# A graph layout stage: roots first, three of seven row scalings on ScalarE, PSUM banks in turn

**Profile.** How to read it: one execution, slowest core, us unless ns; L and a number is a source line. 1 busy time by engine, 2 the same in 40 slices (tenths; PEclk the granted TensorE clock), 3 DMA queues, 4 the chain that set the end, 5 groups by cost and what they waited for, 6 DMA issues and landing times. The chain is left out here.

```text
span 6276.4 us, 89530 instructions
## 1 busy us (share of the span) xinstructions
PE 4241.8 (68%) x16383; PEld 3301.4 (53%) x16384; DVE 3314.8 (53%) x6619; ACT 645.2 (10%) x1572; POOL 4285.4 (68%) x4440
## 2 busy tenths in 40 slices
PE   0255565556655686666666666667789999999926
PEld 0143444444444464444444444445678888888825
DVE  4666665566565565566666666667812222222236
ACT  2000000000000010000000000000532222222214
POOL 6477777777777725777777777774057777777752
PEclk6577778787778788777778788778679999999968
DMA  3333333333333333333333333333532222222259
GB/s 123 112 110 105 106 106 106 106 106 107 106 106 114 106 98 107 108 108 107 108 107 107 107 108 107 107 106 108 164 109 52 68 69 67 68 60 76 60 180 353
DMA packets 372233, 679.83 MB, mean 108 GB/s; under 512 B 99269, under 2 KB 242428, under 8 KB 370409
## 3 DMA queue, kind: packets, MB, share of 16 engines
q0 software_dynamic: 190912, 424.12, 24.9%
q1 hardware_dynamic: 156658, 216.62, 10.2%
q10 hardware_dynamic: 24278, 35.42, 1.6%
HBM read 544.27 MB, written 133.16 MB: 108 GB/s over the span
## 5 line engine op out<-in xcount | busy, mean ns | idle before, releaser
L1020 POOL DMA_INDIRECT v_got<-rows,gnn_idx x1544 | 1459.8, 945 | 608.7 <-issue 470.3
L1020 POOL DMA_INDIRECT u_got<-rows,gnn_idx x1544 | 1490.9, 966 | 470.4 <-issue 470.4
L1541 PE MATMUL ps<-u_got,u_hot 128*128 x3328 | 1151.9, 508 | 799.1 <-issue 366.0
L1254 PE MATMUL ps<-v_got,v_hot 128*128 x3328 | 1139.4, 505 | 673.4 <-DVE Z L1224 336.2
L1541 PEld LDWEIGHTS ps<-u_got,u_hot 128*128 128x128 f32 x3328 | 802.2, 252 | 1143.2 <-issue 1003.3
L2020 POOL DMA_INDIRECT a_got<-rows,ffn_idx x1122 | 1079.5, 962 | 341.9 <-issue 341.9
L1254 PEld LDWEIGHTS ps<-v_got,v_hot 128*128 128x128 f32 x3328 | 800.8, 251 | 942.4 <-issue 803.3
L1350 DVE TENSOR_TENSOR Z<-Z,ps 128x256 f32 x1664 | 698.8, 420 | 784.1 <-PE ps L1541 602.5
L1224 DVE TENSOR_TENSOR Z<-Z,ps 128x256 f32 x1664 | 698.8, 420 | 714.3 <-PE ps L1254 532.7
L2123 PE MATMUL ps<-a_xt,a_w 128*128 128x256 f32 x3136 | 703.3, 380 | 8.7 <-DMA a_b2r<-in_L_ffn_b 8.7
L2134 PE MATMUL ps<-a_w,a_hid 128*128 128x256 f32 x3136 | 700.8, 379 | 0.0
(11 more groups left out here) (408 smaller groups left out, 2859.2 us busy)
## 6 DMA issues: line engine op xcount, KB each, us to landing
made<-a_y SPq DMA_DIRECT2D x49, 1024.0 KB, 4.6
g_y<-made SPq DMA_DIRECT2D x49, 1024.0 KB, 14.7
u_got<-rows ACTq DMA_DIRECT2D x1728, 1.0 KB
v_got<-rows ACTq DMA_DIRECT2D x1728, 1.0 KB
u_got<-rows,gnn_idx POOLq DMA_INDIRECT x1544
v_got<-rows,gnn_idx POOLq DMA_INDIRECT x1544
u_got<-rows SPq DMA_DIRECT2D x1344, 1.0 KB
v_got<-rows SPq DMA_DIRECT2D x1344, 1.0 KB
```

The costliest lines, as they stand in the source:

```text
L1020: nc.gpsimd.indirect_dma_start(out=got[:, g % SLOTS * QT + j, :], out_offset=None, in_=table, in_offset=bass.IndirectOffsetOnAxis(ap=idx[: ...
L1254: m = nc.tensor.matmul(part[:, s % 2, j, :], hot[:, s % 4, j, :], got[:, bass.ds(slots[j], 1), :], start=True, stop=True)
L1541: m = nc.tensor.matmul(part[:, k % 2, j, :], hot[:, k % 4, j, :], got[:, bass.ds(slots[j], 1), :], start=True, stop=True)
```

**Old kernel.**

| what | value |
|---|---|
| median of 3 runs | 6293.95 us (6281.04 to 6295.19) |
| the profiled execution's own time | 6278.15 us |
| span of the profile | 6276.4 us |
| mean granted TensorE clock | 0.817 |
| busy: PE, DVE, ACT, POOL | 68%, 53%, 10%, 68% |
| the stage that is changed, first to last VectorE instruction | 194.2 to 289.2 us |
| table stores of that stage, first issue; DMA engines idle again | 219.7 us; before 260 us |
| gathers of that stage, first to last on GpSimd | 208.1 to 243.3 us |

**Reference program.**

```python
x, src, dst          # 12500 x 256; 200000 edges, sorted by dst
def gcn_conv(x, W, b, src, dst, num_nodes):
    src = concatenate([src, arange(num_nodes)])
    dst = concatenate([dst, arange(num_nodes)])
    deg = segment_sum(ones_like(dst), dst)
    dinv = where(deg > 0, rsqrt(deg), 0.0)
    norm = dinv[src] * dinv[dst]
    out = segment_sum((x @ W)[src] * norm[:, None], dst)
    return out + b
h = gcn_conv(layernorm(x), W1, b1, ...); h = gcn_conv(h, W2, b2, ...)
x = x + batch_norm(h, gamma, beta)
x = x + expert_mixture(layernorm(x), ...)
```

**Change tried.** The degrees' roots move from behind the window work to the start of the VectorE program, and the first scaling of x (group 0) follows them directly; groups 2, 4 and 6 stay where the scalings were. Groups 1, 3 and 5 are scaled by ScalarE, one window at a time. The stores are issued in the order 0, 1, 3, 5, 2, 4, 6. The pieces use two pairs of PSUM banks in turn. In the blocks, ScalarE casts the sources and copies out the turned sources; VectorE does the same for the targets; the casts run up to four blocks ahead, and the two halves of a turned block lie in different banks.

```diff
+TURNS = 4
+BY_ACT = (1, 3, 5)
+BY_DVE = (0, 2, 4, 6)
+STORE_ORDER = (0, 1, 3, 5, 2, 4, 6)
-        back_f = sb("back_f", [P, 2, 2, P])
-        turned = ps[:, 4:6, 0:2 * P].rearrange("p s (f q) -> p s f q", q=P)
+        back_f = sb("back_f", [P, TURNS, 2, P])
+        turned = ps[:, 4:8, 0:P].rearrange("p (f s) q -> p s f q", f=2)
 # sync
-                for g in range(GROUPS):
-                    sp.wait_ge(s_z, g + 1)
+                for g in STORE_ORDER:
+                    if g in BY_ACT:
+                        sp.wait_ge(s_z_act, BY_ACT.index(g) + 1)
+                    else:
+                        sp.wait_ge(s_z, BY_DVE.index(g) + 1)
                     sp.dma_start(node_rows(table, g * GW, GW), group(Z, g)).then_inc(s_t, 16)
 # scalar
                 take_root(nc, act, both[:, :, :], root[:, :, :], s_ask, s_root, 1)
+                act.wait_ge(s_scale, 1)
+                for g in BY_ACT:
+                    for w in range(g * GW, (g + 1) * GW):
+                        m = nc.scalar.activation(Z[:, w, :], Z[:, w, :], ACT.Copy, scale=rstd[:, w:w + 1])
+                    m.then_inc(s_z_act, 1)
+                act.wait_ge(s_src, 32)
+
+                def source(b):
+                    nc.scalar.copy(back_f[:, b % TURNS, 0, :], got_src[:, b, :]).then_inc(s_bf_act, 1)
+                for b in range(TURNS):
+                    source(b)
+                for b in range(blocks):
+                    act.wait_ge(s_tr, b + 1)
+                    nc.scalar.copy(idx[:, b * P:(b + 1) * P], turned[:, b % 2, 0, :]).then_inc(s_out_act, 1)
+                    if b + TURNS < blocks:
+                        source(b + TURNS)
 # vector
                 v.memset(got_src[:, whole_blocks, :], 0).then_inc(s_blank, 1)
+                (the roots, moved here from below: seven VectorE steps and ScalarE's square root)
+                dve.sem_inc(s_scale)
+                scale_rows(nc, Z, rstd, s_z, BY_DVE[0])
                 me.did(v.memset(zero_r[:, :], 0.0))
...
-                for g in range(GROUPS):
+                for g in BY_DVE[1:]:
                     scale_rows(nc, Z, rstd, s_z, g)
                 for q in range(ntb // chunk):
                     at = slice(q * chunk, (q + 1) * chunk)
                     dve.wait_ge(s_rowd, q + 1)
-                    (reads ps banks 3 and 2)
+                    (reads ps banks 3 + q % 2 * 4 and 2 + q % 2 * 4)
...
-                dve.wait_ge(s_src, 32)
                 dve.wait_ge(s_got, 16 * blocks)
+
+                def node(b):
+                    v.tensor_scalar(back_f[:, b % TURNS, 1, :], got_dst[:, b, :], node_c[:, b:b + 1], None,
+                                    ALU.subtract).then_inc(s_bf, 1)
+                for b in range(TURNS):
+                    node(b)
                 for b in range(blocks):
-                    if b >= 2:
-                        dve.wait_ge(s_tr, b - 1)
-                    v.tensor_copy(back_f[:, b % 2, 0, :], got_src[:, b, :])
-                    v.tensor_scalar(back_f[:, b % 2, 1, :], got_dst[:, b, :], node_c[:, b:b + 1], None,
-                                    ALU.subtract).then_inc(s_bf, 1)
                     dve.wait_ge(s_tr, b + 1)
-                    v.tensor_copy(idx[:, b * P:(b + 1) * P], turned[:, b % 2, 0, :])
                     v.tensor_copy(lo_f[:, b * P:(b + 1) * P], turned[:, b % 2, 1, :]).then_inc(s_out, 1)
+                    if b + TURNS < blocks:
+                        node(b + TURNS)
 # tensor
-                    if q:
-                        pe.wait_ge(s_win, q)
+                    if q >= 2:
+                        pe.wait_ge(s_win, q - 1)
...
+                pe.wait_ge(s_win, ntb // chunk)
                 for b in range(blocks):
+                    pe.wait_ge(s_bf_act, b + 1)
                     pe.wait_ge(s_bf, b + 1)
                     if b >= 2:
+                        pe.wait_ge(s_out_act, b - 1)
                         pe.wait_ge(s_out, b - 1)
                     for f in range(2):
-                        m = nc.tensor.transpose(turned[:, b % 2, f, :], back_f[:, b % 2, f, :], c["ident"][:, :])
+                        m = nc.tensor.transpose(turned[:, b % 2, f, :], back_f[:, b % TURNS, f, :], c["ident"][:, :])
                     m.then_inc(s_tr, 1)
```

More of the change, by code:

```diff
@@ L831, in lay_out @@
         lone_t = sb("lone_t", [LONE_ROUNDS, P], I32)
+        s_scale, s_z_act, s_bf_act, s_out_act = (sem(x) for x in ("scale", "z_act", "bf_act", "out_act"))
         s_lone, s_begin, s_kept = (sem(x) for x in ("lone", "begin", "kept"))
@@ L873, in _ @@
                 v.memset(got_src[:, whole_blocks, :], 0).then_inc(s_blank, 1)
+                me.did(v.tensor_scalar(both[:, 0, :], deg[:, :], 1.0, None, ALU.add))
+                me.link(v.tensor_scalar(both[:, 1, :], rstd[:, :], 1.0 / D, EPS, ALU.mult, ALU.add))
+                inverse_root(nc, dve, me, both[:, :, :], root[:, :, :], inv[:, :, :], s_ask, s_root, 1)
+                me.did(v.tensor_copy(dinv[:, :], both[:, 0, :]))
+                me.link(v.tensor_tensor(rstd[:, :], both[:, 0, :], both[:, 1, :], ALU.mult))
+                dve.sem_inc(s_scale)
+                scale_rows(nc, Z, rstd, s_z, BY_DVE[0])
                 me.did(v.memset(zero_r[:, :], 0.0))
@@ L924, in _ @@
                     dve.wait_ge(s_rowd, q + 1)
-                    me.did(v.tensor_scalar(win_row[:, at], ps[QUADRANT:QUADRANT + 1, 3, 0:chunk], float(NW - 1), None, ALU.min))
-                    me.link(v.tensor_tensor(row_of[:, :], ps[0:1, 2, 0:chunk], step_f[0:1, at], ALU.add))
+                    me.did(v.tensor_scalar(win_row[:, at], ps[QUADRANT:QUADRANT + 1, 3 + q % 2 * 4, 0:chunk], float(NW - 1), None, ALU.min))
+                    me.link(v.tensor_tensor(row_of[:, :], ps[0:1, 2 + q % 2 * 4, 0:chunk], step_f[0:1, at], ALU.add))
                     dve.sem_inc(s_win)
@@ L966, in _ @@
                     at = slice(q * chunk, (q + 1) * chunk)
-                    if q:
-                        pe.wait_ge(s_win, q)
-                    nc.tensor.matmul(ps[:, 3, 0:chunk], c["ones"][0:NW, :], after[0:NW, at], start=True, stop=True)
-                    nc.tensor.matmul(ps[0:1, 2, 0:chunk], down[0:NW, 1:2], after[0:NW, at], start=True,
+                    if q >= 2:
+                        pe.wait_ge(s_win, q - 1)
+                    nc.tensor.matmul(ps[:, 3 + q % 2 * 4, 0:chunk], c["ones"][0:NW, :], after[0:NW, at], start=True, stop=True)
+                    nc.tensor.matmul(ps[0:1, 2 + q % 2 * 4, 0:chunk], down[0:NW, 1:2], after[0:NW, at], start=True,
                                      stop=True).then_inc(s_rowd, 1)
```

**Predicted.** VectorE's chain was taken to bound the layout, with nothing changed behind the barrier: 11.4 + 6 + 10 = 27 us off, 6294 - 27 = 6267, stated as 6265 us because the profiled and lowest runs lie below the median; range 6250 to 6280.

**Effect.** The kernel needs nearly the same time, 0.49% less.

The changed kernel takes 6263.5 us (median of 6 runs, 6259.55 to 6264.85), the kernel before 6294.76 us in its 6 runs (6281.04 to 6297.45). The ratio is 0.9951, with a 95% interval of 0.9939 to 0.9963: the change makes the kernel about 31 us faster, between 23 and 38.

The account below looks back on a forecast made before the run.

Parts of the forecast that it names:

- VectorE's chain sets when the convolution starts: Layout, some 95 us between two barriers: VectorE runs almost without a gap; the table's stores and gathers end before it.
- Three scalings on ScalarE take away 11.4 us: Layout: three of seven scalings of x, 3.82 us each, leave VectorE; ScalarE's 42 row operations need 17 us.
- The pieces get about 6 us shorter: Layout: of three 2.94 us waits for a piece, the first goes and about half of each other stays.
- The blocks take 11 us, paced by TensorE's 0.78 us: Layout: thirteen blocks fall from 20.9 us to 11 with filling and draining, worth about 10 us.
- The gathers finish before the blocks want them: Layout: gathers start about 8 us later, but beside three scalings instead of seven they finish sooner, before the blocks.
- Without the roots' move the stores and ScalarE could not start early: Layout: the roots only change place, but that move was said to be needed for stores and ScalarE to start early.
- The danger named: slower gathers in the convolutions: Behind the layout: 3088 gathers at 21 ns more would be 65 us, giving about 6330 us; slower by over 0.3%: 0.04.
- the last 2 us of the forecast: Whole time: 6267 us lowered to 6265 because the profiled run and the lowest run lie below the median.

**Why the prediction was right in time, and which of its steps missed.**

The main cause of the measured outcome is VectorE's own chain in the layout, which is 27.8 us shorter up to the next convolution: 96.2 us before, 68.4 us after, and the same two lengths in a second pair of profiles. Three terms make it up, and each was shown by putting it back alone and reading the layout to the convolution's first instruction. With all seven scalings on VectorE again it took 78.5 us, 10.1 us more. With one pair of PSUM banks for the pieces it took 73.2 us, 4.8 us more. With the blocks cast and copied by VectorE alone, one at a time, it took 80.8 us, 12.4 us more. That is 27.4 us together, the first two net of the 1.2 us wait for the gathers, which was gone in those runs. In the first pair of profiles the scalings, pieces and blocks are 11.3, 6.1 and 12.2 us shorter; the wait for the gathers takes 1.2 us and the moved roots 1.1 us back, and the window work is 0.4 us shorter, which makes the 27.8 us. The whole time fell by 31.3 us between the medians, and 27.8 us lies inside the interval of 23 to 38; the 3.5 us between them are well inside the spread of the part behind the layout, which took 5986.0 and 6003.6 us in two profiles of the kernel before alone.

What the prediction said, point by point:

- *VectorE's chain sets when the convolution starts, not the stores or the gathers.* Right, but by less than it sounds. After the change the stores are through 3.9 us before the barrier opens (29.7 us before the change), and VectorE waits 1.2 us for the gathers. With the roots put back behind the window work, the stores held the barrier for 1.4 us.
- *Three scalings on ScalarE take away 11.4 us, at 401 ns a row operation.* Right: 11.3 us less on VectorE, and 42 operations in 16.86 us, which is 401 ns each.
- *The pieces get about 6 us shorter, since two of the four are made ahead.* Right: 15.7 us became 9.6 us, with 1.17 and 1.45 us left of two waits.
- *The blocks take 11 us, paced by TensorE's 0.78 us.* This term was mis-sized: they take 8.7 us. TensorE does set the pace, busy for 7.6 of 7.94 us, but at 0.61 us a block and not 0.78. The 0.78 us of waiting was the time from a cast to the end of two transposes with TensorE idle for 0.91 us in front of them. With casts made ahead TensorE runs on from one block to the next, all 26 transposes in those 7.94 us, and a block takes 0.67 us, filling and draining included. The gain was 12.2 us where 10 were forecast. A wait in a chain of steps is a delay; it is not the pace that the waited-for engine can keep.
- *The gathers finish before the blocks want them.* Wrong: VectorE waits 1.21 us for them. The gathers start 8.6 us later, about as forecast, but they don't finish sooner. The prediction took it that a gather gets in beside every scaling, as the seven gathers of 3.5 us each did before. In the changed kernel one gather lasted 12.26 us, through all three, and the last was issued 53 us into the layout (before: 49 us), while VectorE comes to the blocks after 57 us instead of 74. Its data came 5.3 us after that; whether the stores, which filled the DMA engines then, held them up was not tested. With the roots put back, the last gather was issued 42 us into the layout and VectorE did not wait for it.
- *Without the roots' move the stores and ScalarE could not start early.* The early start was hardly there for the stores and without use for ScalarE. The stores stand behind another list in SyncE's queue, which waits for VectorE until 22.5 us into the layout, and they start at 22.9 us instead of 25.5. ScalarE did start early, 5.2 us into the layout, 16 us sooner than any scaling before. But with the roots (nine VectorE instructions) and the first scaling put back, it still finished its 42 operations and four casts some 17 us before the blocks wanted them. That run took 67.95 us for the layout against 68.38 us, so the move of the roots is worth nothing here.
- *The danger named: slower gathers in the convolutions.* It did not come. They were 3 to 4 ns slower in the first profile after, and that looked like it. But two further profiles on one chip gave 948 ns for the second convolution's gathers in both kernels, and the part behind the layout took 5998.4 us with the change and 6003.6 us without.

So the number, 6265 us against a measured 6263.5, owes something to luck. Errors cancel in it: the blocks gave 2 us more than forecast, the wait for the gathers and the moved roots took 1.2 and 1.1 us of it back. And the 1.5 us by which it missed are less than two things that no term of the sum stands for: the last 2 us of the forecast, taken off for the kernel before's quicker runs, and the 3.5 us of the measured gain that lie outside the layout.

**What to carry to other kernels.**

When one engine runs a stage without a gap, price a change by the terms that leave its chain, and then ask what ends next: here the stores were less than 4 us behind, and a further cut on VectorE alone would meet them. Look at what stands ahead of a store in its queue before expecting an earlier producer to bring an earlier store. When two single profiles differ by less than the sum of the stage's terms, split the span at a barrier and compare the unchanged part across several executions before putting the rest down to the change.

**What the runs showed of the hardware.**

A gather on GpSimd can be held up through several VectorE instructions in a row, and not merely through one. Beside a scaling of Z (VectorE, two operands in SBUF) a gather of about 0.94 us took 3.5 us in the kernel before, each ending about 0.9 us behind the end of a scaling. The gather that began 0.02 us before the first of the seven scalings (which started at 215.79 us) was not held up:

```profile
215.77 0.94 POOL L859 DMA_INDIRECT t_got_dst<-dst_rows,t_row_i  x1 [0.31 <-issue]
217.02 3.49 POOL L859 DMA_INDIRECT t_got_dst<-dst_rows,t_row_i  x1 [0.30 <-issue]
```

In the changed kernel a gather that began at 218.56 us, 0.05 us after the first of three scalings, lasted until 230.82 us, 0.8 us behind the last of them. With all seven scalings on VectorE, six of them in a row, it lasted 23.66 us, as GpSimd's timeline of that run shows:

```profile
219.36 23.66 POOL L885 DMA_INDIRECT t_got_dst<-dst_rows,t_row_i  x1 [0.30 <-issue]
```

With the roots put back, the gathers took 3.5 us each again. In all runs in which one was held up through the row, it had begun 0.04 or 0.05 us after the first scaling of the row; those of 3.5 us had begun 1.1 us or more after the start of a scaling. Why a gather slips in between two scalings in one kernel and not in the other was not tested.

The Trainium skill, page "SBUF — State Buffer", section "Who interferes with whom", says that a VectorE instruction with two SBUF inputs contends with a GpSimd instruction that reads SBUF; the 3.5 us beside a scaling agree with that, as the gather takes its row numbers from SBUF. The same section infers why `tensor_tensor` did not stall DMA in a probe: it takes only the read side of the ports that the two engines share, and generating descriptors needs the write side. For these gathers, which also read row numbers, that is no protection: 3.5, 12.26 and 23.66 us instead of 0.94.

The first small VectorE instruction of the moved roots took 1.23 us instead of 0.20 us. It ended at 193.78 us, 0.06 us after GpSimd's 1.51 us fill of a counter tile, which began at 192.21 us. With the roots put back, the same instruction took 0.21 us. That the fill held it up is inferred from these times; no run changed the fill.
